# A third weight buffer, loaded from the scalar queue, in an RWKV layer with a gated mixture of experts

**Trace summary.** One profiled execution on the slowest core, in us unless ns is written; L12 is line 12 of the kernel. 1 busy time (PEld: TensorE's weight loads), 2 busy tenths in 40 slices (PEclk: granted clock), 3 DMA queues, 4 the chain that ended last, 5 costly groups with the idle time before them and its releaser, 6 DMA issues.

```text
span 9102.1 us, 84870 instructions; the slowest of 8 cores (9067.9 to 9102.1 us)
## 1 busy us (share of the span) xinstructions
PE 6722.4 (74%) x31196; PEld 3888.8 (43%) x31572; DVE 1905.6 (21%) x3205; ACT 1163.5 (13%) x2430; POOL 853.6 (9%) x1372
## 2 busy tenths in 40 slices
PE   5555675475969796759697967587888765878889
PEld 4555662232644442326444433255444322554444
DVE  2222122434110102241101011522010125120110
ACT  3333201101110001011100010011000011110000
POOL 4333100000100000001000000010000000100000
PEclk9999999687989897879898988798999977989989
DMA  8989501111646463116454541154555511554545
GB/s 253 278 277 279 166 19 40 53 56 53 189 119 193 141 194 121 57 39 189 126 185 150 183 143 56 39 166 142 168 163 169 171 43 36 163 147 153 185 150 183
DMA packets 595819, 1283.01 MB, mean 141 GB/s; under 512 B 43211, under 2 KB 317900, under 8 KB 595412
## 3 DMA queue, kind: packets, MB, share of 16 engines
q0 software_dynamic: 170368, 608.26, 21.8%
q1 hardware_dynamic: 335060, 472.14, 17.4%
q10 hardware_dynamic: 89984, 197.16, 7.1%
HBM read 1159.95 MB, written 117.44 MB: 140 GB/s over the span
## 4 chain that ended last, share of the span: by engine, by line
PE 62%; DVE 14%; DMA 12%; ACT 6%; issue 4%; POOL 1%; DVEq 1%; ACTq 0%; SPq 0%; POOLq 0%
PE P_E L1133 7%; PE P_F L1133 7%; PE P_A L665 5%; PE P_B L665 4%; DMA wdownHL<-absB 4%; PE P_A L913 4%; PE P_F L950 4%; PE P_E L950 3%; PE P_B L913 3%; PE P_D L1133 3%; PE P_A L1133 3%; PE P_B L1133 3%; PE P_C L1133 3%; PE P_A L1081 3%; DMA absB<-wgateHL 2%
## 5 line engine op out<-in xcount | busy, mean ns | idle before, releaser
L665 PE MATMUL P_A<-B_mix,wbuf 128*128 128x512 f32 (+1 forms) x960 | 437.5, 614 | 300.3 <-DVE B_mix L647 204.3
L1133 PE MATMUL P_E<-wbuf,C_k 128*128 128x512 bf16 x2008 | 494.6, 379 | 9.1 <-DMA wbuf<-wdownHL 5.2
L1133 PE MATMUL P_F<-wbuf,C_k 128*128 128x512 bf16 x2024 | 496.9, 379 | 2.1
L913 PE MATMUL P_A<-absB,wbuf 128*128 128x256 bf16 x3072 | 371.6, 280 | 139.9 <-DVE absB L890 135.4
L1124 POOL DMA_DIRECT2D wbuf<-wdownHL x344 | 183.1, 532 | 2551.5 <-PE P_F L1133 1347.1
L665 PEld LDWEIGHTS P_A<-B_mix,wbuf 128*128 128x128 f32 x960 | 192.8, 210 | 536.7 <-issue 536.7
L344 PE MATMUL P_A<-wrcT,rxT 128*128 128x8 f32 x1024 | 227.4, 360 | 237.6 <-ACT rxT L339 228.0
L665 PE MATMUL P_B<-B_mix,wbuf 128*128 128x512 f32 (+1 forms) x960 | 402.8, 573 | 0.0
L310 DVE TENSOR_TENSOR absB<-D_v,absB 128x1024 bf16<-128x1024 f32 x208 | 254.9, 1225 | 704.6 <-ACT absB L307 704.3
L913 PEld LDWEIGHTS P_A<-absB,wbuf 128*128 128x128 bf16 x3072 | 306.8, 100 | 214.5 <-issue 148.9
L344 PE MATMUL P_B<-wrcT,rxT 128*128 128x8 f32 x1024 | 227.3, 360 | 222.8 <-ACT rxT L339 214.2
(11 more groups left out here) (312 smaller groups left out, 9363.9 us busy)
## 6 DMA issues: line engine op xcount, KB each, us to landing
wbuf<-wdownHL SPq DMA_DIRECT2D x344, 512.0 KB, 4.4
wbuf<-wdownHL POOLq DMA_DIRECT2D x344, 512.0 KB, 3.9
absB<-wdownHL ACTq DMA_DIRECT2D x336, 512.0 KB, 4.4
rxt<-xall SPq DMA_DIRECT2D x128, 512.0 KB, 5.6
D_v<-wdownT POOLq DMA_DIRECT2D x128, 512.0 KB, 7.0
wdownHL<-absB POOLq DMA_DIRECT2D x256, 256.0 KB, 5.4
wbuf<-fwkeyHL POOLq DMA_DIRECT2D x128, 512.0 KB, 5.1
wbuf<-fwkeyHL SPq DMA_DIRECT2D x128, 512.0 KB, 5.0
```

The costliest lines, as they stand in the source:

```text
L665: on("tensor", lambda e, ci=ci, co=co, dbw=dbw, pa=pa, w=w: e.matmul(pa[:, 0:w], wbuf[dbw][:, ci * 128:(ci + 1) * 128], B_mix[:, ci * BLK ...
L913: on("tensor", lambda e, ci=ci, dbw=dbw, bk=bk, wo=wo, ao=ao: e.matmul(bk[:, 0:256], wbufB[dbw][:, ci * 256 + wo:ci * 256 + wo + 128], abs ...
L1133: on("tensor", lambda e, jl=jl, half=half, p=p, wb_ap=wb_ap, mo=mo, ho=ho, wo=wo: e.matmul(dslice(p, jl, half), C_B[:, ho + mo * 256 + jl ...
```

**Old kernel.**

- time, 3 runs: 9096.14, 9862.28, 10158.91 us (median 9862.28)
- profiled execution, its time: 9103.73 us
- its span, slowest core: 9102.1 us (all cores 9067.9 to 9102.1)
- mean granted TensorE clock of that core: 0.899
- TensorE matmul busy: 6722.4 us, 74%
- VectorE, ScalarE, GpSimd busy: 1905.6, 1163.5, 853.6 us
- device memory traffic: 140 GB/s over the span
- chain that ended last, by engine: TensorE 62%, VectorE 14%, DMA 12%, ScalarE 6%

**Task.**

```python
xn = _layernorm(x)
# recurrent layer, D = 1024, F = 4096
k = mix_k(ln1(xn)) @ w_key;  v = mix_v(ln1(xn)) @ w_value
r = mix_r(ln1(xn)) @ w_recept
x2 = xn + wkv(exp(time_decay), time_first, k, v) * sigmoid(r) @ w_output
fk = fmix_k(ln2(x2)) @ f_w_key
fr = fmix_r(ln2(x2)) @ f_w_recept
s = x2 + sigmoid(fr) * (square(relu(fk)) @ f_w_value)
# mixture of 8 experts, top 2, capacity by position over all tokens
combine = gates_of_top2(xn @ w_router.T)
hidden = silu(xn @ w_gate.T)
y = sum_e combine[:, e:e+1] * (hidden @ w_down[e].T)
out = x + s * silu(y)
```

**Modification.** The projections of stage B (from the second block on), the output projection of stage O, and the three products of stage F get a third slot in rotation, loaded from the scalar queue. Its memory is `absB` (now seen as f32, `absF`) or, for the two large products of stage F, `C_k`, which is free by then. In the router loop every second tile's input is loaded from the scalar queue and no longer from SyncE's. Stages S, L2 and M stay as they are.

```diff
     for g in range(GT if not skip_routing else 0):
         gi, ti = g // GB, g % GB
         db = g % 2
-        on("sync", lambda e, g=g, db=db: dma(e, rxt[db][:], xall[g * 128:(g + 1) * 128, :]),
+        on("sync" if db == 0 else "scalar",
+           lambda e, g=g, db=db: dma(e, rxt[db][:], xall[g * 128:(g + 1) * 128, :]),
            wait=[("t", t_after_tr[g - 2])] if g >= 2 else None, inc=f"qr{db}", k=16)
...
     WQE = {0: "gpsimd", 1: "sync", 2: "scalar"}
...
-    def proj_from_B(Wd, dst, c0, c1, sigmoid=False, evac_wait=None):
+    def proj_from_B(Wd, dst, c0, c1, sigmoid=False, evac_wait=None, nsl=3):
...
-            dbw = wcnt[0] % 2
+            sl = wcnt[0] % nsl
             wcnt[0] += 1
-            on("gpsimd" if dbw == 0 else "sync", lambda e, co=co, dbw=dbw, Wd=Wd: e.dma_start(
-                out=wbuf[dbw].rearrange("p (ci o) -> p ci o", o=128),
+            wb_ap = wbuf[sl] if sl < 2 else absF[:, 0:D]
+            g0 = wguard[sl] if sl < 2 else wguard3[0]
+            qn = "qw2" if sl == 2 else f"qw{sl}"
+            on(WQE[sl], lambda e, co=co, wb_ap=wb_ap, Wd=Wd: e.dma_start(
+                out=wb_ap.rearrange("p (ci o) -> p ci o", o=128),
                 in_=Wd.rearrange("(ci p) o -> p ci o", p=128)[:, :, co * 128:(co + 1) * 128]),
-               wait=[("t", wguard[dbw])], inc=f"qw{dbw}", k=16)
+               wait=[("t", g0)] + (SPLITG if sl == 2 else []), inc=qn, k=16)
...
     def stageB(b):
+        nsl = 3 if b >= 1 else 2
...
     def stageO(b):
-            dbw = wcnt2[0] % 2
+            sl = wcnt2[0] % (3 if b >= 1 else 2)
+            wb_ap = wbuf2[sl] if sl < 2 else absF[:, D:2 * D]
...
     def stageF(b):
+        wgF3k[0] = max(wgF3k[0], fl.cnt["t"])
+        wgF3v[0] = max(wgF3v[0], fl.cnt["t"])
...
             def emit_fk(co):
-                dbw = wcnt[0] % 2
+                sl = wcnt[0] % 3
+                wb_ap = wbufB[sl] if sl < 2 else C_B[:, 0:2 * D]
+                gw = [("t", g0)] + SPLITG + ([("v", mark["vC"])] if sl == 2 else [])
+                on(WQE[sl], lambda e, co=co, wb_ap=wb_ap: e.dma_start(
...
             def emit_chain_vk(co):
-                dbw2 = wcnt2[0] % 2
+                sl2 = wcnt2[0] % 3
+                wb2_ap = wbuf2B[sl2] if sl2 < 2 else C_B[:, 2 * D:4 * D]
+                gw = [("t", g0)] + SPLITG + ([("v", mark["vC"])] if sl2 == 2 else [])
+                on(WQE[sl2], lambda e, co=co, wb2_ap=wb2_ap: e.dma_start(
```

More of the change, by code:

```diff
@@ L184, in build_program @@
     wbuf2B = [w.bitcast(BF16) for w in wbuf2]
-    absB = sb("absB", [128, 2 * DM], BF16)
+    absF = sb("absF", [128, DM])
+    absB = absF.bitcast(BF16)
     cnt_sb = sb("cnt_sb", [1, 1040])
@@ L603, in _emit_blocks @@
     wbufB, wbuf2B, absB, SPLITG = g("wbufB"), g("wbuf2B"), g("absB"), g("SPLITG")
+    absF = g("absF")
     fwkeyHL_d, fwvalHL_d, wgateHL_d, wdownHL_d = (
@@ L615, in _emit_blocks @@
     wguard3 = [0]
+    wguard4 = [0]
+    wgF3k = [0]
+    wgF3v = [0]
     WQE = {0: "gpsimd", 1: "sync", 2: "scalar"}
@@ L654, in proj_from_B @@
         for co in range(NCH):
-            dbw = wcnt[0] % 2
+            sl = wcnt[0] % nsl
             wcnt[0] += 1
-            on("gpsimd" if dbw == 0 else "sync", lambda e, co=co, dbw=dbw, Wd=Wd: e.dma_start(
-                out=wbuf[dbw].rearrange("p (ci o) -> p ci o", o=128),
+            wb_ap = wbuf[sl] if sl < 2 else absF[:, 0:D]
[3 more added lines that the diff above has]
+                out=wb_ap.rearrange("p (ci o) -> p ci o", o=128),
                 in_=Wd.rearrange("(ci p) o -> p ci o", p=128)[:, :, co * 128:(co + 1) * 128]),
-               wait=[("t", wguard[dbw])], inc=f"qw{dbw}", k=16)
+               wait=[("t", g0)] + (SPLITG if sl == 2 else []), inc=qn, k=16)
             pname = "P_A" if co % 2 == 0 else "P_B"
             pa = PS[pname]
-            wt = now(f"qw{dbw}") + wsrc + [pfree[pname]]
+            wt = now(qn) + wsrc + [pfree[pname]]
             for ci in range(NCH):
-                on("tensor", lambda e, ci=ci, co=co, dbw=dbw, pa=pa, w=w: e.matmul(
-                    pa[:, 0:w], wbuf[dbw][:, ci * 128:(ci + 1) * 128],
+                on("tensor", lambda e, ci=ci, co=co, wb_ap=wb_ap, pa=pa, w=w: e.matmul(
+                    pa[:, 0:w], wb_ap[:, ci * 128:(ci + 1) * 128],
                     B_mix[:, ci * BLK + c0:ci * BLK + c1],
@@ L669, in proj_from_B @@
                    wait=wt if ci == 0 else None, inc="t" if ci == NCH - 1 else None)
-            wguard[dbw] = fl.cnt["t"]
+            if sl < 2:
+                wguard[sl] = fl.cnt["t"]
+            else:
+                wguard3[0] = fl.cnt["t"]
             wte = now("t") + (evac_wait or [])
@@ L683, in stageB @@
         wA = [("v", mark["pf_evac"])]
+        nsl = 3 if b >= 1 else 2
         mix_into_B(6, 0, BLK, wextra=wA + now("t"))
-        proj_from_B(wkey_d, C_k, 0, BLK)
+        proj_from_B(wkey_d, C_k, 0, BLK, nsl=nsl)
         mix_into_B(7, 0, BLK, wextra=now("t"))
-        proj_from_B(wval_d, D_v, 0, BLK)
+        proj_from_B(wval_d, D_v, 0, BLK, nsl=nsl)
         if rng is not None:
@@ L697, in stageB @@
             proj_from_B(wrec_d, A_x1T, rng[0], rng[1], sigmoid=True,
-                        evac_wait=[("v", mark["bnd1"])])
+                        evac_wait=[("v", mark["bnd1"])], nsl=nsl)
     def stageS(b):
@@ L766, in stageO @@
         for ci in range(NCH):
-            dbw = wcnt2[0] % 2
+            sl = wcnt2[0] % (3 if b >= 1 else 2)
             wcnt2[0] += 1
[L769 to L772, removed]
+            wb_ap = wbuf2[sl] if sl < 2 else absF[:, D:2 * D]
+            g0 = wguard2[sl] if sl < 2 else wguard4[0]
+            qn = "qv2" if sl == 2 else f"qv{sl}"
+            on(WQE[sl], lambda e, ci=ci, wb_ap=wb_ap: e.dma_start(
+                out=wb_ap[:], in_=wout_d[ci * 128:(ci + 1) * 128, :]),
+               wait=[("t", g0)] + (SPLITG if sl == 2 else []), inc=qn, k=16)
+            wt = now(qn) + [("v", mark[f"osr{ci}"])] + (wps if ci == 0 else [])
             first = True
@@ L777, in stageO @@
                     pa = PS[pn]
-                    on("tensor", lambda e, ci=ci, jj=jj, half=half, pa=pa, off=off, dbw=dbw: e.matmul(
+                    on("tensor", lambda e, ci=ci, jj=jj, half=half, pa=pa, off=off, wb_ap=wb_ap: e.matmul(
                         pa[:, off:off + 512], D_v[:, ci * BLK + jj * 128:ci * BLK + jj * 128 + 128],
-                        wbuf2[dbw][:, half * 512:(half + 1) * 512],
+                        wb_ap[:, half * 512:(half + 1) * 512],
                         start=(ci == 0), stop=(ci == NCH - 1)),
@@ L784, in stageO @@
                     first = False
-            wguard2[dbw] = fl.cnt["t"]
+            if sl < 2:
+                wguard2[sl] = fl.cnt["t"]
+            else:
+                wguard4[0] = fl.cnt["t"]
         wte = now("t")
@@ L849, in stageF @@
         for ci in range(NCH):
-            dbw = wcnt2[0] % 2
+            sl = wcnt2[0] % 3
             wcnt2[0] += 1
[L852 to L855, removed]
+            wb_ap = wbuf2[sl] if sl < 2 else absF[:, D:2 * D]
+            g0 = wguard2[sl] if sl < 2 else wguard4[0]
+            qn = "qv2" if sl == 2 else f"qv{sl}"
+            on(WQE[sl], lambda e, ci=ci, wb_ap=wb_ap: e.dma_start(
+                out=wb_ap[:], in_=fwrec_d[ci * 128:(ci + 1) * 128, :]),
+               wait=[("t", g0)] + (SPLITG if sl == 2 else []), inc=qn, k=16)
+            wt = now(qn) + wsrc + ([pfree[p] for p in ("P_A", "P_B", "P_C", "P_D", "P_E", "P_F")] if ci == 0 else [])
             first = True
@@ L859, in stageF @@
                     pn, off = OPS[jj][half]
-                    on("tensor", lambda e, ci=ci, jj=jj, half=half, pn=pn, off=off, dbw=dbw: e.matmul(
+                    on("tensor", lambda e, ci=ci, jj=jj, half=half, pn=pn, off=off, wb_ap=wb_ap: e.matmul(
                         PS[pn][:, off:off + 512], B_mix[:, ci * BLK + jj * 128:ci * BLK + jj * 128 + 128],
-                        wbuf2[dbw][:, half * 512:(half + 1) * 512],
+                        wb_ap[:, half * 512:(half + 1) * 512],
                         start=(ci == 0), stop=(ci == NCH - 1)),
@@ L878, in stageF @@
         on("vector", lambda e: e.tensor_copy(bnd2[:, 0:NCH], C_k[:, BLK - 1::BLK]), inc="v")
+        mark["vC"] = fl.cnt["v"]
         u1tB = u1t.bitcast(BF16)
@@ L899, in emit_fk @@
             def emit_fk(co):
-                dbw = wcnt[0] % 2
+                sl = wcnt[0] % 3
                 wcnt[0] += 1
-                on("gpsimd" if dbw == 0 else "sync", lambda e, co=co, dbw=dbw: e.dma_start(
-                    out=wbufB[dbw][:, 0:2 * D].rearrange("p (ci o) -> p ci o", o=256),
+                wb_ap = wbufB[sl] if sl < 2 else C_B[:, 0:2 * D]
+                g0 = wguard[sl] if sl < 2 else wgF3k[0]
+                qn = "qw2" if sl == 2 else f"qw{sl}"
+                gw = [("t", g0)] + SPLITG + ([("v", mark["vC"])] if sl == 2 else [])
+                on(WQE[sl], lambda e, co=co, wb_ap=wb_ap: e.dma_start(
```

(37 more changed lines are left out.)

**After the run.** New time over old: 1.0855, so slower.

| | before | after |
|---|---|---|
| ratio of the times, 95% interval | 1 | 1.0855, 1.0825 to 1.0884 |
| lowest time, median of ten | 9096.14, 9492.17 us | 9882.77, 10217.70 us |
| core read below: its span | 9102.1 us | 9872.1 us (core 2) |

A forecast was written before the change was run, and what follows sets the result against it. The prediction took TensorE to set the pace where the change acts. Projections 224 us, FFN second product 100 and routing 100 summed to +424 us on the fastest run, 9096 us, giving 9520 us, range 9300 to 10300.

The forecast's parts named there:

- The main cause: Projections, FFN, router: scalar-queue loads issue only after ScalarE's preceding activations, which wait for matmuls; +424 us in sum.
- No gain from a third buffer: Projections and FFN: TensorE hardly waits for weights, so a third buffer has almost nothing to remove.
- Projections: Projection column chunks: about 7 late loads in each of four blocks, 28 x 8 us, 224 us added.
- Router: Router loop: every second tile's input issued behind the split's casts, 2 us for each of about 52 pairs, 100 us.
- FFN: FFN products: second product's load about 1.2 us late for 85 of 256 chunks, 100 us; first product's just in time.
- The other side: All loads early, router stores eased: 1 us off each of 104 tiles, about 9000 us; chance within 2% 0.09.

**Why the prediction got the direction right and about half of the size.**

**The main cause, as forecast.** The forecast added 424 us to the lowest time before, 9096 us; the lowest time after was 9882.77 us, 787 more. The kernel became slower because the loads given to the scalar queue are issued in ScalarE's program order, behind activations that wait for the matmuls (in the router, the stores) just before, and so land after TensorE needs them. With nothing changed but the place of these loads in ScalarE's program, on the same queue and into the same buffers, the kernel took 1.0072 of the time before the change (1.0034 to 1.0110) instead of 1.0855.

**No gain from a third buffer: right.** The prediction read from the idle rows that TensorE hardly waited for weights in these stages. With the loads issued earlier, and next to no wait for them left, the third buffer still gained nothing (1.0072).

**Projections, forecast 28 late loads of 6 us idle and 2 us of slower matmuls, 224 us: right.** In the trace after the change the projections' matmuls waited for the third weight slot like this (total us, times):

```profile
DMA absF<-wrec: 67.4, 10
DMA absF<-wkey: 57.2, 9
DMA absF<-wval: 56.6, 9
```

28 waits, 181.2 us, 6.5 us each. The mean granted clock of these stretches was 0.81 to 0.85, against 0.89 to 0.91 before the change, and TensorE's busy time rose by 68 us over the four blocks of 512 tokens (753.5 against 685.1), 2.4 us for each wait. The sum is 249 us.

**Router, forecast 2 us for each of 52 pairs of 128-token tiles, 100 us: the failed step.** It measured 292 us, 5.6 us a pair. The prediction had the right chain, a late odd tile that holds up ScalarE's copies and the casts behind them, but priced it by an estimate with no row behind it, and had no term for the stores behind the casts, which write the split weights to device memory. Before the change these stores set the pace: between 300 and 900 us ScalarE's casts waited 379.9 us for them, and the DMA engines were 91% busy. After it ScalarE waited 292.9 us in the same stretch for the transposes of late tiles; while it waits nothing new is cast and stored, and the DMA engines were 69% busy. That the lost transfer time is not made up later is read from these rows. With the load issued one tile earlier the DMA engines were 86% busy again, and 273 of the 292 us came back.

**FFN, forecast 85 loads of the second product late by 1.2 us, 100 us, and the first product just in time: the second mis-sized term.** (The forecast's own rows give 1.0 us: the cast ends at 2456.93, a load takes 4.4, TensorE needs it at 2460.31.) The loop grew by 219 us. The second product waited 132.3 us for its third slot, in 71 waits. The first product was late too: its waits for the third slot and for VectorE sum to 181 us, 140 before, so 41 us. TensorE's busy time rose by 54 us (1379.7 against 1325.5), 47 of them in blocks 2 and 3, where the mean granted clock was 0.93 and 0.92, 0.98 before; the three parts sum to a little more than the 219. The prediction used one landing time, the median of 4.4 us of another stage. The first product's third-slot loads took a median of 6.3 us, the second's 3.7 and 3.5 in blocks 1 and 4 and 6.7 and 5.5 in blocks 2 and 3, where the slot rotations of the two products were out of step. With the rotations put in step at the start of every loop, the loops of blocks 2 and 3 fell from 434 and 427 us to 365 and 359; on a core with a clock of 0.95 to 0.96 they had taken 405 and 417.

**The other side,** that ScalarE reaches these loads early and the router's stores are eased, did not occur: the router's matmuls waited 547.9 us for the odd tiles' input.

**The range.** The lowest time and the median after the change, 9882.77 and 10217.70 us, lie inside the stated 9300 to 10300, but by luck: its upper part was there for the spread of the unchanged kernel's times, while the sum of the mechanism gave 9520.

The Trainium skill, on its page "DMA: Bandwidth & Descriptors" (section "Issuing engines are not separate DMA queues"), says that DMAs started by different engines run on the same 16 DMA engines and interleave, and that starting them from several engines saves only the issuing time. The traces are in line with that: one projection's weights landed in a median of 5.3 us from the scalar queue, 5.0 and 4.3 from the other two, and the third queue bought no time even when its loads came early (1.0072).

**What to carry to other kernels.**

A load on the queue of an engine that also computes is issued when that engine gets to it, so place it in the program ahead of the work that waits for the previous result; moving it by one chunk or tile took the loss from 8.55% to 0.7% here. Before adding a buffer or a queue, look in the idle column for waits on loads: if there are none, there is nothing to win. They stand elsewhere in this kernel: in stage M's gate product, which was left as it is, TensorE waited 307.4 us before the change for the slot that the scalar queue loads. Whether issuing those loads earlier wins this time was not tried. When a wait is added upstream of a stage that transfers bound, price it as lost transfer time, not as a delay that overlaps: in the router it cost 292 us and not 100.

**What was not expected of the hardware.**

A 512 KB row-contiguous load on the scalar queue landed in a median of 4.4 us in the expert stage, but loads of the same size for the FFN's second product took medians of 3.5 to 6.7 us from block to block, by which other loads they met. After an idle of 6.3 us the next sixteen projection matmuls ran partly at the lower of TensorE's two clock levels, 10.07 us where the sixteen after them took 7.03. Over the 28 late loads of the projections this added 68 us to 181.2 us of waiting, a third more.
